# The entry of a cross attention reordered: three value groups into the loop's first tiles, nine heads of sums on the pooling path

## The chip, the cores and the metric

The kernel runs on one core of one Trainium2 chip. The metric is the device time of one execution in microseconds. The kernel before takes 214.47 us (median of three runs, 214.26 to 214.49).

## What is computed

Two layers of a small perceiver on x of shape (2, 128, 128), with a context of shape (2, 2048, 128), all in float32:

```python
x = x + softmax(ln(x) @ ctx^T) @ ctx             # stage A, softmax over the context
x = x + self_attention(ln(x))                    # stage B, 16 heads of 8
x = x + mx_quantised_linear(ln(x))               # stage C
# stage D: 16 heads of 8; the softmax runs over axis=1, the 128 QUERIES
q = ln(x) @ Wq + bq; k = ctx @ Wk + bk; v = ctx @ Wv + bv
sm = softmax(einsum('nlhd,nshd->nlhs', q, k) / sqrt(8), axis=1)
x = x + einsum('nlhs,nshd->nlhd', sm, v) @ Wo + bo
x = x + causal_linear_attention(ln(x))           # stage E
x = x + moe(ln(x))                               # stage F, 32 experts, top 8
```

The change lies at the end of stage C and in stage D. Since the softmax of stage D runs over the queries, each context position has its own maximum and sum for every head, and the reciprocal of a sum can be multiplied into the row of values of that position.

## The kernel before

The five engines run their own streams written out by hand (one function for each), which meet only at semaphores. Each engine carries out its stream in order, so a wait holds everything behind it on that engine.

**The entry of stage D** begins while stage C is still under way. `keys(k)` and `keys_rest(k)` make eight groups of transposed keys (512 context positions each); ScalarE and VectorE copy them to SBUF in two parts, and SyncE stores them to DRAM, from where each pair of tiles loads its keys again. `values(k)` (L1089) makes a group of 512 rows of values in one PSUM bank; `v_copy(k)` (L570, ScalarE) copies it to `vx`, and `bias_values(k)` (L501, GpSimd) adds the bias there. All eight value groups are made by TensorE before the loop: 0 to 3 between the small operations of stage C and of the layer norm, 4, 5 and 6 after the query projection, 7 after the first three scores. Groups 0 to 3 belong to batch 0, 4 to 7 to batch 1; a loop tile uses a quarter of a group.

Stage C ends with a transposition of `xn` (L1294), its copy by ScalarE (L650), the projection (L1303), and a layer norm: statistics on VectorE, the power on GpSimd (`layer_norm(3)`, L438), normalising on VectorE (L774), a transposition (L1075) and its copy (L552). Then come four query groups g (four heads each): projection (L1319), `queries_high` on ScalarE (L661), `qsel` on VectorE (L924), and the head masks, which three engines share: `qst` on VectorE (L929), `spread_queries` on ScalarE (L666), the fourth head on GpSimd (L510). `scores` of a group waits for all three.

**The loop** has 32 tiles t (16 for each batch), of four steps k = 4t to 4t + 3, one for each query group. For each k, TensorE makes the scores (L1341) in PSUM bank k % 6, VectorE takes the maxima over the queries (`maxima`, L935), TensorE subtracts them by a matmul into the same bank (`shift`, L1348), and ScalarE takes the exponential. For even k that is one ACTIVATE of 512 columns (`exps`, L689), whose sums are made elsewhere: GpSimd adds halves (L529) and quarters (L536), and VectorE reduces the rest (`sums`, L940). For odd k (`exps_heads`, L698) there are four ACTIVATEs of 128 columns, each followed by a read of the accumulator, which gives the head's sum. Two tiles later VectorE takes the reciprocals (L951), GpSimd scales the values (L522), and three tiles later TensorE applies them (`apply`, L1362, 16 matmuls).

TensorE's order in tile t is: shift(4t), scores(4t+3), shift(4t+1), scores(4t+4), apply(t-3), scores(4t+5), shift(4t+2), scores(4t+6), shift(4t+3). VectorE's: maxima(4t) to maxima(4t+2), sums(t-2), maxima(4t+3), reciprocals(t-2). ScalarE starts the loop when the eight `v_copy` are behind it. GpSimd adds the biases of groups 4 to 7 after tiles 3, 6, 9 and 12. After tile 15, VectorE masks the heads of batch 0 (L955) and apply(16) waits for that.

## Time and profile before

| | us |
|---|---|
| median of three runs | 214.47 |
| the profiled execution | 215.5 |
| its span | 213.7 |
| PE busy (share of the span) | 206.2 (96%) |
| DVE busy | 164.5 (77%) |
| ACT busy | 152.1 (71%) |
| POOL busy | 112.3 (53%) |
| largest lines of the chain that ended last | L698 13%, L1341 10%, L1362 8%, L1348 7% |

PE is TensorE (PEld its weight loads), DVE VectorE, ACT ScalarE, POOL GpSimd, SP SyncE. Busy time counts overlapping instructions once. The ends of an engine's instructions overlap the starts of the next, so that an engine's pace is read from starts. All times in the sections below count from the start of the span. The granted clock of TensorE is given as a share of full speed. The loop runs from about 66 to 164 us.

### The profile page before, as it was taken

The page shows a single profiled execution, that of the slowest core. Times are in us where ns is not written, and L with a number is a line of the kernel's source. Part 1 is how long each engine was busy: PE and PEld are TensorE (multiplying, and loading weights), DVE is VectorE, ACT ScalarE, POOL GpSimd, SP SyncE. Part 2 cuts the span into 40 slices and gives each one's busy share as a digit, 9 for nine tenths or more (in the row PEclk, how much of TensorE's full clock was granted, in tenths as well). Part 3 has the DMA queues.
Part 4 walks back from the last instruction along what each step waited for, and adds up shares of the span by engine and source line. Part 5 has one row for each costly group of instructions (what it writes and reads, how often), then busy time and mean ns, then how long its engine had stood idle before and what let it go on. Part 6 is the DMA issues. An engine that isn't in the chain of part 4 may idle for free.

```text
span 213.7 us, 5201 instructions
## 1 busy us (share of the span) xinstructions
PE 206.2 (96%) x1680; PEld 141.6 (66%) x1680; DVE 164.5 (77%) x378; ACT 152.1 (71%) x683; POOL 112.3 (53%) x168
## 2 busy tenths in 40 slices
PE   7999999999899899999999999999999999999995
PEld 6568973674896465566556556655666668778984
DVE  3385858569379989999999999999996476654754
ACT  2356166529689999999999999999997155375320
POOL 4770036300567689889897768787776160100000
PEclk9999999999999999999999999999999999999999
DMA  5945009955910354598799532421000000006910
GB/s 118 364 115 124 7 1 255 206 136 159 288 48 20 87 130 102 126 207 160 179 163 252 135 100 78 117 67 41 2 2 3 0 3 0 3 6 174 192 29 25
DMA packets 38488, 22.58 MB, mean 106 GB/s; under 512 B 4889, under 2 KB 37310, under 8 KB 38334
## 3 DMA queue, kind: packets, MB, share of 16 engines
q1 hardware_dynamic: 38318, 22.20, 42.7%
q8 instruction: 13, 0.21, 0.5%
q14 instruction: 13, 0.11, 0.2%
q10 hardware_dynamic: 144, 0.07, 0.1%
HBM read 17.63 MB, written 4.36 MB: 103 GB/s over the span
## 4 chain that ended last, share of the span: by engine, by line
PE 61%; ACT 20%; DMA 8%; issue 5%; DVE 2%; SPq 2%; POOL 1%; ACTq 0%; DVEq 0%
ACT arena L698 13%; PE PS L1341 10%; PE PS L1362 8%; PE PS L1348 7%; DMA big<-wscr 5%; ACT arena L689 4%; PE PS L1246 4%; PE PS L1146 3%; PE PS L1111 3%; PE PS L1089 3%; PE PS L1078 3%; PE PS L1506 2%; DMA cx<-in_ctx_dram 2%; PE PS L1432 2%; PE PS L1194 2%
## 5 line engine op out<-in xcount | busy, mean ns | idle before, releaser
L935 DVE TENSOR_REDUCE mD<-PS 128x4 fp32r<-128x512 f32 x128 | 82.8, 672 | 3.8 <-PE PS L1341 2.3
L698 ACT ACTIVATE arena<-PS 128x128 f32<-128x128 f32 x256 | 78.3, 461 | 0.0
L698 ACT ACTIVATION_READ_ACCUMULATOR arena<-PS 128x1 f32 x256 | 73.8, 394 | 0.0
L1341 PE MATMUL PS<-qst,kst 128*128 128x512 f32 x128 | 54.9, 433 | 1.2 <-ACT arena L698 1.0
L689 ACT ACTIVATE arena<-PS 128x512 f32<-128x512 f32 x64 | 49.0, 766 | 0.4 <-PE PS L1348 0.4
L529 POOL TENSOR_TENSOR half<-arena 128x512 f32<-128x512 f32 x31 | 39.8, 1283 | 13.7 <-ACT arena L689 13.4
L1348 PE MATMUL PS<-mD,minus_r 128*128 128x512 f32 x128 | 43.9, 382 | 0.3 <-DVE mD L935 0.3
L1341 PEld LDWEIGHTS PS<-qst,kst 128*128 128x128 f32 x128 | 23.8, 187 | 22.7 <-issue 8.9
L1362 PE MATMUL PS<-arena,vs 128*32 128x256 f32 x512 | 34.1, 385 | 0.1
L1348 PEld LDWEIGHTS PS<-mD,minus_r 128*128 128x128 f32 x128 | 24.0, 188 | 4.7 <-DVE mD L935 1.8
L438 POOL TENSOR_TENSOR rstd<-mv,mhalf 128x1 f32<-128x1 f32 x12 | 6.5, 552 | 34.9 <-DVE mv L763 34.8
L536 POOL TENSOR_TENSOR quart<-half 128x256 f32<-128x256 f32 x31 | 22.6, 730 | 0.1
L1362 PEld LDWEIGHTS PS<-arena,vs 128*32 128x32 f32 x512 | 13.4, 109 | 14.0 <-issue 7.5
L522 POOL TENSOR_TENSOR vs<-big,rz 128x128 f32<-128x128 f32 x32 | 13.1, 408 | 5.2 <-DVE rz L951 3.1
L738 ACT ACTIVATE arena<-PS,vcol 128x256 f32<-128x256 f32 (+1 forms) x17 | 8.1, 474 | 8.4 <-PE PS L1497 8.3
L501 POOL TENSOR_TENSOR big<-big,rowb 128x512 f32<-128x512 f32 x8 | 10.2, 1281 | 7.0 <-ACT big L570 7.0
L940 DVE TENSOR_REDUCE z<-quart 128x8 f32<-128x256 f32 x31 | 12.7, 410 | 0.3 <-POOL quart L536 0.3
L1032 DVE SCALAR_TENSOR_TENSOR arena<-PS,vcol,arena 128x256 f32<-128x256 f32 (+1 forms) x17 | 8.2, 483 | 5.2 <-ACT arena L738 5.2
L484 POOL TENSOR_TENSOR vm<-v,onesm 128x128 f32<-128x128 f32 x16 | 6.7, 457 | 6.5 <-DVE v L990 3.3
L1496 PE MATMUL PS<-xnT,cxT 128*128 128x256 f32 x32 | 9.7, 386 | 0.0
L1497 PE MATMUL PS<-xnT,cxT 128*128 128x256 f32 x32 | 9.5, 379 | 0.0
L1506 PE MATMUL PS<-wd,arena 128*128 128x128 f32 x64 | 8.9, 281 | 0.1
(216 smaller groups left out, 328.5 us busy)
## 6 DMA issues: line engine op xcount, KB each, us to landing
kst<-kscr SPq DMA_DIRECT2D x64, 128.0 KB, 3.0
kscr<-khi SPq DMA_DIRECT2D x8, 256.0 KB, 3.4
kscr<-arena SPq DMA_DIRECT2D x8, 256.0 KB, 3.6
big<-wscr SPq DMA_DIRECT2D x2, 640.0 KB, 9.5
cx<-in_ctx_dram SPq DMA_DIRECT2D x4, 256.0 KB, 4.6
cx<-in_ctx_dram SPq DMA_DIRECT2D x1, 1024.0 KB, 7.1
big<-wscr SPq DMA_DIRECT2D x2, 256.0 KB, 4.4
wxq<-in_L_xattn_Wq_dram SPq DMA_DIRECT2D x4, 64.0 KB, 4.0
```

The costliest lines, as they stand in the source:

```text
L501: nc.gpsimd.tensor_tensor(rows, rows, rowb[:, RB_XV:RB_XV + 1, :].broadcast_to([128, 4, D]), ALU.add).then_inc(v_biased_ready, 1)
L522: nc.gpsimd.tensor_tensor(vs[:, t % TSLOTS, :, :].rearrange("p g (h d) -> p (g h) d", h=GH), vx[:, t // NT, t % NT, :].rearrange("p (h d) ...
L529: nc.gpsimd.tensor_tensor(half[:, t % 2, :, :, :], ex[:, t % TSLOTS, 0:G:2, :, 0:T // 2], ex[:, t % TSLOTS, 0:G:2, :, T // 2:T], ALU.add). ...
L536: nc.gpsimd.tensor_tensor(quart[:, t % TSLOTS, :, :, :], half[:, t % 2, :, :, 0:T // 4], half[:, t % 2, :, :, T // 4:T // 2], ALU.add).the ...
L689: nc.scalar.activation(ex[:, t % TSLOTS, k % G, :, :].rearrange("p h t -> p (h t)"), PS[:, k % SBANKS, :], ACT.Exp, scale=SCALE).then_inc( ...
L698: last = nc.scalar.activation(ex[:, t % TSLOTS, k % G, h, :], PS[:, k % SBANKS, T * h:T * h + T], ACT.Exp, scale=SCALE, accum_out=z[:, t % ...
L935: v.tensor_reduce(mD[:, k % MSLOTS, :], PS[:, k % SBANKS, :].rearrange("p (h t) -> p h t", h=GH), AX.X, ALU.max).then_inc(d_max_ready, 1)
L940: v.tensor_reduce(z[:, t % TSLOTS, 0:G:2, :], quart[:, t % TSLOTS, :, :, :], AX.X, ALU.add).then_inc(d_sums_ready, 1)
L1341: mm(PS[:, k % SBANKS, :], kst[:, t // 2 % KPAIRS, G * (t % 2) + g, :], qst[:, t // NT, g, :, :].rearrange("p h t -> p (h t)"), start=True ...
L1348: mm(PS[:, k % SBANKS, :], minus_r[:, :], mD[:, k % MSLOTS, :, None].broadcast_to([128, GH, T]), start=False, stop=True, skip_group_check= ...
L1362: last = mm(PS[32 * g:32 * g + 32, heads_bank(t // NT, part), 2 * T * part:2 * T * part + 2 * T], vs[:, t % TSLOTS, g, :], ex[:, t % TSLOT ...
L1506: last = mm(PS[:, 6 + b, 0:D], hidden[:, n, T * b:T * b + T] if n else hidden[0:I + E, 0, T * b:T * b + T], wd[:, n - 1, :] if n else wds[ ...
```

## The change

GpSimd takes the power of `layer_norm(3)` ahead of `bias_values(0)`. The copy of stage C's transposed `xn` moves from ScalarE to VectorE, and TensorE's order there changes: half of `values(0)` ahead of the transposition, the last `keys_rest`, the other half and `values(1)` after the projection.

The query groups are taken in the order 0, 2, 1, 3, so that groups 0 and 1 go through `exps` and 2 and 3 through `exps_heads`. VectorE puts maxima(0) between the second and the third query group and maxima(1) between the third and the fourth. ScalarE puts `spread_queries(2)`, `v_copy(4)` and `spread_queries(3)` behind its first exponential.

TensorE makes value group 3's second half and group 4 between the first scores, and groups 5, 6 and 7 in tiles 0, 1 and 2 of the loop, half behind scores(4t+4) and half behind shift(4t+2). These three are copied and biased in one operation of VectorE (`loop_values`), which stands behind maxima(4t+3); GpSimd keeps the bias of groups 0 to 4 alone.

Nine heads instead of eight are summed by halves and quarters: the ninth, head 8, is the first of the odd step k % 4 = 1, and its accumulator is no longer read. SyncE's wait on the value rows, ahead of the small loads of stage F's weights, goes away; one ahead of `wg` comes in.

```diff
@@ -40,6 +40,8 @@
...
+GROUP = [0, 2, 1, 3]
+SUMMED = 9
@@ -48,8 +50,9 @@
...
-V_BIAS_TILES = [3, 6, 9, 12]
-V_BANK = [4, 5, 6, 4, 5, 4, 6, 7]
+V_BIAS_TILES = [3]
+V_BANK = [4, 5, 6, 4, 5, 7, 6, 7]
+V_LOOP = 5
@@ -385,7 +391,6 @@
...
-                    sp.wait_ge(v_rows_ready, CHUNKS)
@@ -399,6 +404,7 @@
...
+                    sp.wait_ge(v_loop_ready, CHUNKS - V_LOOP)
@@ -501,12 +507,12 @@
...
+            layer_norm(3)
             bias_values(0)
-            layer_norm(3)
             bias_values(1)
...
@@ -526,15 +534,16 @@
...
-                nc.gpsimd.tensor_tensor(half[:, t % 2, :, :, :], ex[:, t % TSLOTS, 0:G:2, :, 0:T // 2],
-                                        ex[:, t % TSLOTS, 0:G:2, :, T // 2:T], ALU.add).then_inc(d_halves_ready, 1)
+                summed = ex_heads[:, t % TSLOTS, 0:SUMMED, :]
+                nc.gpsimd.tensor_tensor(half[:, t % 2, :, :], summed[:, :, 0:T // 2],
+                                        summed[:, :, T // 2:T], ALU.add).then_inc(d_halves_ready, 1)
...
-                nc.gpsimd.tensor_tensor(quart[:, t % TSLOTS, :, :, :], half[:, t % 2, :, :, 0:T // 4],
-                                        half[:, t % 2, :, :, T // 4:T // 2], ALU.add).then_inc(d_quarters_ready, 1)
+                nc.gpsimd.tensor_tensor(quart[:, t % TSLOTS, :, :], half[:, t % 2, :, 0:T // 4],
+                                        half[:, t % 2, :, T // 4:T // 2], ALU.add).then_inc(d_quarters_ready, 1)
...
@@ -646,23 +655,19 @@
...
-            for k in range(1, 3):
-                v_copy(k)
...
-            v_copy(3)
+            v_copy(1)
...
@@ -672,11 +677,8 @@
...
-            spread_queries(2)
-            v_copy(4)
-            spread_queries(3)
-            for k in range(5, CHUNKS):
-                v_copy(k)
+            v_copy(2)
+            v_copy(3)
@@ -686,22 +688,31 @@
...
-                    last = nc.scalar.activation(ex[:, t % TSLOTS, k % G, h, :], PS[:, k % SBANKS, T * h:T * h + T],
-                                                ACT.Exp, scale=SCALE,
-                                                accum_out=z[:, t % TSLOTS, k % G, h:h + 1])
+                    if GH * g + h < SUMMED:
+                        nc.scalar.activation(ex[:, t % TSLOTS, g, h, :], PS[:, k % SBANKS, T * h:T * h + T],
+                                             ACT.Exp, scale=SCALE)
+                    else:
+                        last = nc.scalar.activation(ex[:, t % TSLOTS, g, h, :], PS[:, k % SBANKS, T * h:T * h + T],
+                                                    ACT.Exp, scale=SCALE,
+                                                    accum_out=z[:, t % TSLOTS, g, h:h + 1])
...
+                if u == 0:
+                    spread_queries(2)
+                    v_copy(4)
+                    spread_queries(3)
@@ -911,6 +922,8 @@
...
+            dve.wait_ge(c_xdT_psum_ready, 1)
+            v.tensor_copy(xnT[:, :, :], PS[:, 7, 0:B * T].rearrange("p (b t) -> p b t", b=B)).then_inc(c_xdT_ready, 1)
@@ -937,11 +953,12 @@
...
-                v.tensor_reduce(z[:, t % TSLOTS, 0:G:2, :], quart[:, t % TSLOTS, :, :, :], AX.X, ALU.add).then_inc(d_sums_ready, 1)
+                v.tensor_reduce(z_heads[:, t % TSLOTS, 0:SUMMED], quart[:, t % TSLOTS, :, :], AX.X, ALU.add).then_inc(d_sums_ready, 1)
...
@@ -956,12 +973,26 @@
...
+            def loop_values(k):
+                dve.wait_ge(kv_psum_ready, CHUNKS + k + 1)
+                v.tensor_tensor(vx[:, k // 4, 4 * (k % 4):4 * (k % 4) + 4, :],
+                                PS[:, V_BANK[k], :].rearrange("p (j d) -> p j d", j=4),
+                                rowb[:, RB_XV:RB_XV + 1, :].broadcast_to([128, 4, D]), ALU.add).then_inc(v_loop_ready, 1)
+            queries(0)
+            queries(1)
+            maxima(0)
+            queries(2)
+            maxima(1)
+            queries(3)
...
+                if t < CHUNKS - V_LOOP:
+                    loop_values(V_LOOP + t)
@@ -1287,16 +1318,13 @@
...
-            values(0)
-            keys_rest(CHUNKS - 1)
+            values(0, (0,))
...
-            residual(3, 0)
-            pe.wait_ge(k_low_act_ready, 5)
-            values(1, (0,))
-            residual(3, 1)
...
+                residual(3, b)
@@ -1304,34 +1332,33 @@
...
-            values(1, (1,))
+            keys_rest(CHUNKS - 1)
+            values(0, (1,))
+            pe.wait_ge(k_low_act_ready, 5)
+            values(1)
+            norm_T(2, (0,))
...
-            values(2)
+            values(2, (0,))
+            norm_T(2, (1,))
+            values(2, (1,))
...
-            norm_T(2, (0,))
...
-            norm_T(2, (1,))
-            values(3, (1,))
...
-            pe.wait_ge(v_rows_ready, 2)
-            values(4)
-            pe.wait_ge(v_rows_ready, 4)
-            values(5)
-            values(6)
...
@@ -1374,22 +1401,36 @@
...
-            for k in range(AHEAD):
-                scores(k)
-            values(7)
+            scores(0)
+            values(3, (1,))
+            scores(1)
+            pe.wait_ge(v_rows_ready, 2)
+            values(4)
...
-                scores(4 * t + 3)
-                shift(4 * t + 1)
+                if t == 0:
+                    scores(2)
+                    shift(1)
+                    scores(3)
+                else:
+                    scores(4 * t + 3)
+                    shift(4 * t + 1)
...
+                if t < CHUNKS - V_LOOP:
+                    if t == 2:
+                        pe.wait_ge(v_loop_ready, 1)
+                    values(V_LOOP + t, (0,))
...
+                if t < CHUNKS - V_LOOP:
+                    values(V_LOOP + t, (1,))
```

## Rows read from the trace of the kernel before

**Rows 1.** The page's costliest groups: count, busy us, mean ns, idle before.

```profile
L529 POOL TENSOR_TENSOR half<-arena 128x512 f32<-128x512 f32 x31 | 39.8, 1283 | 13.7 <-ACT arena L689 13.4
L536 POOL TENSOR_TENSOR quart<-half 128x256 f32<-128x256 f32 x31 | 22.6, 730 | 0.1
```

**Rows 2.** Busy time by stretch: PE, PEld, DVE, ACT, POOL; then PE clock, DMA.

```profile
84.00:96.00 12.00, 12.00 (x97) 7.29 (x96) 11.49 (x25) 12.00 (x74) 10.49 (x14) 1.00 0.73 168
69.00:75.00 6.00, 4.90 (x20) 2.63 (x24) 5.78 (x12) 6.00 (x39) 4.23 (x6) 1.00 0.33 87
```

**Rows 3.** Timeline, end of stage C: start us, length us, engine, line, operation, tiles.

```profile
52.46 0.62 DVE L910 SCALAR_TENSOR_TENSOR xn<-qt,rstd,qsc 128x128 f32<-128x128 f32 x2
52.96 1.16 PE L1089 MATMUL PS<-wxv,cxT 128*128 128x128 f32 x8
54.19 0.38 PE L1294 MATMUL PS<-ident,xn 128*128 128x128 f32 x2
55.45 0.39 ACT L650 COPY xnT<-PS 128x256 f32<-128x256 f32 x1
55.63 1.27 POOL L501 TENSOR_TENSOR big<-big,rowb 128x512 f32<-128x512 f32 x1 [7.01 <-ACT big L570]
55.88 0.71 PE L1303 MATMUL PS<-wT,xnT 128*128 128x128 f32 x4 [0.42 <-ACT xnT L650]
57.02 1.06 POOL L438 TENSOR_TENSOR rstd<-mv,mhalf 128x1 f32<-128x1 f32 x2
```

**Rows 4.** Timeline of the query groups and the values behind them.

```profile
60.77 0.48 DVE L924 SCALAR_TENSOR_TENSOR qsel<-PS,vcol,ehi 128x256 fp32r<-128x256 f32 x1 [1.42 <-ACT ehi L661]
61.20 2.84 PE L1089 MATMUL PS<-wxv,cxT 128*128 128x128 f32 x24
61.28 0.40 ACT L666 ACTIVATE qst<-qsel,mask 128x128 fp32r<-128x128 f32 x1
61.35 0.84 POOL L510 TENSOR_SCALAR qst<-qsel,mask 128x128 fp32r<-128x128 f32 x1 [2.02 <-DVE qsel L924]
```

**Rows 5.** Timeline of the loop's first tiles, single steps of several engines.

```profile
63.80 0.48 PE L1341 MATMUL PS<-qst,kst 128*128 128x512 f32 x1
64.31 4.29 DVE L935 TENSOR_REDUCE mD<-PS 128x4 fp32r<-128x512 f32 x7
...
66.15 0.60 ACT L689 ACTIVATE arena<-PS 128x512 f32<-128x512 f32 x1
...
66.79 0.21 ACT L698 ACTIVATION_READ_ACCUMULATOR arena<-PS 128x1 f32 x1
66.89 0.29 ACT L698 ACTIVATE arena<-PS 128x128 f32<-128x128 f32 x1
...
76.23 0.38 PE L1348 MATMUL PS<-mD,minus_r 128*128 128x512 f32 x1
76.65 0.75 ACT L689 ACTIVATE arena<-PS 128x512 f32<-128x512 f32 x1
```

**Rows 6.** The chain that ended last: start us, length us, what.

```profile
67.78 0.49 ACT arena L689
...
122.23 0.69 DVE mD L935
122.97 0.48 PE PS L1348
```

**Rows 7.** Timeline of TensorE: the starts of five of the 32 applies.

```profile
74.90 1.07 PE L1362 MATMUL PS<-arena,vs 128*32 128x256 f32 x16
...
120.48 1.07 PE L1362 MATMUL PS<-arena,vs 128*32 128x256 f32 x16
124.22 1.07 PE L1362 MATMUL PS<-arena,vs 128*32 128x256 f32 x16
...
130.21 1.07 PE L1362 MATMUL PS<-arena,vs 128*32 128x256 f32 x16
...
160.26 1.07 PE L1362 MATMUL PS<-arena,vs 128*32 128x256 f32 x16
```

More of the change, by code:

```diff
@@ L154, in perceiver @@
         mD = sb("mD", [128, MSLOTS, GH], F32R)
-        half = sb("half", [128, 2, 2, GH, T // 2])
-        quart = sb("quart", [128, TSLOTS, 2, GH, T // 4])
+        ex_heads = arena[:, 0:ESLOTS * 8 * T].rearrange("p (n h t) -> p n h t", n=TSLOTS, h=H)
+        half = sb("half", [128, 2, SUMMED, T // 2])
+        quart = sb("quart", [128, TSLOTS, SUMMED, T // 4])
         z = sb("z", [128, TSLOTS, G, GH])
+        z_heads = z[:, :, :, :].rearrange("p n g h -> p n (g h)")
         rz = sb("rz", [128, TSLOTS, G, GH])
@@ L502, in bias_values @@
                                         ALU.add).then_inc(v_biased_ready, 1)
+            layer_norm(3)
             bias_values(0)
-            layer_norm(3)
             bias_values(1)
-            for g in range(G):
-                gp.wait_ge(d_q_parts_ready, g + 1)
+            for i, g in enumerate(GROUP):
+                gp.wait_ge(d_q_parts_ready, i + 1)
                 nc.gpsimd.tensor_scalar(qst[:, 0, g, 3, :], qsel[:, 0, g, :].bitcast(F32), mask4[:, 3:4], None,
@@ L517, in scale_values @@
                 gp.wait_ge(d_rsums_ready, t + 1)
-                if t % 4 == 0:
+                if t % 4 == 0 and t // 4 < V_LOOP:
                     gp.wait_ge(v_biased_ready, t // 4 + 1)
+                elif t % 4 == 0:
+                    gp.wait_ge(v_loop_ready, t // 4 - V_LOOP + 1)
                 if t >= TSLOTS:
@@ L548, in _, with xnT_copy @@
         def _(act):
-            def xnT_copy(k):
-                for b in range(B):
+            def xnT_copy(k, batches=range(B)):
+                for b in batches:
                     act.wait_ge(xnT_psum_ready, B * k + b + 1)
@@ L648, in _, with queries_high, spread_queries @@
             v_copy(0)
-            act.wait_ge(c_xdT_psum_ready, 1)
-            nc.scalar.copy(xnT[:, :, :], PS[:, 7, 0:B * T].rearrange("p (b t) -> p b t", b=B)).then_inc(c_xdT_ready, 1)
-            for k in range(1, 3):
-                v_copy(k)
             xnT_copy(2)
-            v_copy(3)
+            v_copy(1)
             act.wait_ge(consts_dve_ready, 3)
-            def queries_high(g):
-                act.wait_ge(d_q_psum_ready, g + 1)
-                nc.scalar.activation(ehi[:, g, :], PS[:, g, 0:B * T], ACT.Identity, bias=vcol_odd[:, g:g + 1],
+            def queries_high(i):
+                g = GROUP[i]
+                act.wait_ge(d_q_psum_ready, i + 1)
+                nc.scalar.activation(ehi[:, g, :], PS[:, i, 0:B * T], ACT.Identity, bias=vcol_odd[:, g:g + 1],
                                      scale=oddq[:, 0:1]).then_inc(d_q_high_ready, 1)
-            def spread_queries(g):
-                act.wait_ge(d_q_parts_ready, g + 1)
+            def spread_queries(i):
+                g = GROUP[i]
+                act.wait_ge(d_q_parts_ready, i + 1)
                 nc.scalar.activation(qst[:, 0, g, 2, :], qsel[:, 0, g, :].bitcast(F32),
@@ L693, in exps_heads @@
                 t, k = u // 2, 2 * u + 1
+                g = GROUP[k % G]
                 act.wait_ge(d_shifted_ready, k + 1)
@@ L921, in _, with queries @@
             v.tensor_scalar(vcol_odd[:, :], vcol[:, V_XQ:V_XQ + G], oddq[:, 0:1], None, ALU.mult).then_inc(consts_dve_ready, 1)
-            for g in range(G):
-                dve.wait_ge(d_q_high_ready, g + 1)
-                v.scalar_tensor_tensor(qsel[:, :, g, :], PS[:, g, 0:B * T].rearrange("p (b t) -> p b t", b=B),
+            def queries(i):
+                g = GROUP[i]
+                dve.wait_ge(d_q_high_ready, i + 1)
+                v.scalar_tensor_tensor(qsel[:, :, g, :], PS[:, i, 0:B * T].rearrange("p (b t) -> p b t", b=B),
                                        vcol[:, V_XQ + g:V_XQ + g + 1],
@@ L957, in heads_out @@
                                 ALU.mult).then_inc(d_heads_masked, 1)
+            def loop_values(k):
[9 more added lines that the diff above has]
+            queries(3)
             for t in range(TILES):
-                for k in range(4 * t, 4 * t + 3):
+                for k in range(max(4 * t, 2), 4 * t + 3):
                     maxima(k)
@@ L1295, in _ @@
             last.then_inc(c_xdT_psum_ready, 1)
-            residual(3, 0)
-            pe.wait_ge(k_low_act_ready, 5)
-            values(1, (0,))
-            residual(3, 1)
+            for b in range(B):
+                residual(3, b)
             pe.wait_ge(c_xdT_ready, 1)
@@ L1354, in apply @@
                 if t == 0:
[L1355 removed]
+                    pe.wait_ge(v_loop_ready, 2)
                 if t == NT:
[L1357 removed]
+                    pe.wait_ge(v_loop_ready, CHUNKS - V_LOOP)
                 if t == NT:
```

33 lines of the change are left out of this document (17 added, 16 removed).

## The prediction

> **What bounds the kernel now.** I read the page's shares first: TensorE is busy 96% of the span, ScalarE 71%, VectorE 77%, so that no engine alone explains 213.7 us, and the stages have to be read one by one. The stretches show the loop: from 84 to 96 us TensorE and ScalarE are busy 12.00 of 12.00 us and VectorE 11.49 [rows 2]. Three engines are within 5% of each other, and relief on one shifts the end to the next. The starts of the applies give the pace. From apply(0) at 74.90 to apply(28) at 160.26 there are 28 tiles in 85.36 us; one of them is 0.75 too long (120.48 to 124.22, 3.74 instead of 2.99), where batch 1 begins, and the last lacks one scores matmul (0.22). That leaves (85.36 - 0.75 + 0.22) / 28 = 3.03 us for a tile. The two tiles behind the long one, where ScalarE has just had a pause, take 5.99 together (124.22 to 130.21) [rows 7]. So TensorE alone needs 2.99, and ScalarE, with slightly more than that, sets 3.03. Before apply(0), from 69 to 75 us, TensorE is busy only 4.90 of 6.00 us and ScalarE all of it [rows 2]: there ScalarE sets the pace, and VectorE runs ahead of it, seven maxima one behind the other from 64.31 on, one each (4.29 - 0.69) / 6 = 0.60 us [rows 5].
>
> In the entry, the end of stage C and the layer norm form one chain from VectorE's last `xn` (53.08) over the transposition (54.19), ScalarE's copy (55.45) and the projection (55.88) to the powers (57.02) [rows 3], and on to the first query group (60.77) and its masks (GpSimd's, 61.35 + 0.84 = 62.19, is the last) [rows 4]. The first scores start only at 63.80 [rows 5], since 24 value matmuls (2.84 us) stand ahead of them [rows 4].
>
> **The end of stage C.** A value group takes 8 matmuls at 0.11 us, half a group 0.45, plus 0.1 where the operand type changes [rows 3, 4]. With half a group ahead of it the transposition starts at 52.96 + 0.45 + 0.1 = 53.51 and ends at 53.89. VectorE is free then. Its copy of 256 columns isn't in the trace. A maximum over 512 from PSUM takes 0.69, 0.39 without 256 columns at 0.60 / 512 us each [rows 5]; an operation of two operands over 256 takes 0.48 [rows 4]. I take 0.41. Projection at 53.95 + 0.41 + 0.06 = 54.42 instead of 55.88: **1.46 us earlier**. `keys_rest(7)` and its copy come about 1 us later, but SyncE's queue of stores is that long. The order of power and bias gives nothing by itself: the bias ends at 56.90 and the power starts at 57.02 today [rows 3]. In the new order `v_copy(0)` comes later than the power, and a bias in front would cost about 2 us. So the order is needed to keep the 1.46, no gain beyond.
>
> **First scores.** All steps up to `qsel(0)` shift by 1.46 to 1.5: 59.3, GpSimd's mask from 59.87 to 60.71 (its second bias ends at about 59.7 and just doesn't delay it). One half group of values fits in meanwhile. Scores(0) at 60.75 instead of 63.80: **3.05 us earlier**.
>
> **Tile 0.** From here I follow each stream by these steps: scores to maxima 0.51 [rows 5]; maxima to shift 0.74 [rows 6]; shift to exponential 0.42 [rows 5]; maxima 0.60 each; a query group 0.86 on VectorE, of it 0.51 to `qsel`'s end and 0.35 behind; GpSimd's mask 0.84 [rows 4]; exponential 0.49 [rows 6], four heads 1.02 (half a tile less 0.49); one matmul of 512 columns 0.22, 0.3 behind the values. VectorE: maxima(0) 61.26, `queries(2)` 61.87, maxima(1) 62.73, `queries(3)` 63.33. TensorE: scores(1) 61.6, values(4) to 62.7, shift(0) 62.74, exponential 63.24 (now 66.15 [rows 5]). Scores(2) needs `spread_queries(2)`, which ScalarE does only behind that exponential: 63.73 + 0.40 [rows 4], scores(2) at 64.2. ScalarE's copy and second spread end at 64.9; shift(1) 64.44, scores(3) 64.98, scores(4) 65.2, half a value group to 65.87, scores(5), shift(2) 66.18, the other half to 66.85 and its drain to 67.0. ScalarE waits 0.7 and 0.5 us here.
>
> **The wait that is added.** `loop_values(5)` holds VectorE until both halves of value group 5 are made: VectorE is done with maxima(3) at 66.1 and waits to 67.06. Behind it stands maxima(4), for which its scores have been ready since 65.7, and for maxima(4) wait shift(4) and the next exponential. The operation isn't in the trace; nearest is one of VectorE over 512 columns from PSUM (0.69, pace 0.60) [rows 5], the bounds are 0.39 (half the columns) and GpSimd's 1.27 for the same addition [rows 3]; I take 0.60. So maxima(4) at 67.66, exponential k = 4 at 68.8. In tiles 1 and 2 this closes a ring, counted from maxima(4t): shift(4t) 0.74, maxima(4t+1) to shift(4t+1) 1.34, scores(4t+4) to 1.55, half group to 2.2, scores(4t+5), shift(4t+2) at 2.5, half group with drain to 3.35, `loop_values` 3.4 to 4.0, and the next maxima. **A tile takes 4.0 us instead of 3.0**: maxima(8) at 71.66, and 0.15 more for the reciprocals, maxima(12) at 75.83. VectorE's lead, which filled the pipe before, never forms. Shift(12) 76.56, shift(13) 77.16, scores(16), apply(0) at 77.7 instead of 74.90: **2.8 us later**, though ScalarE started 2.9 us earlier.
>
> **The rest of the loop.** One accumulator read of eight goes, 0.10 us of a tile on ScalarE (66.79 to 66.89) [rows 5]; bounds 0 and 0.21. ScalarE then needs less than TensorE, and the tile falls to TensorE's 2.99: 28 x 0.04 = **1.1 us** back. VectorE's reduction grows by 32 columns, 0.04, against 0.51 us of slack in 12 [rows 2]. GpSimd's two additions grow by an eighth, (1.283 + 0.730) / 8 = 0.25 us of a tile [rows 1]; with `scale_values` it needs about 2.7 of 2.99. Its one remaining late bias (1.28, after tile 3) makes the sums of tile 4 some 0.5 late on VectorE, whose maxima have 0.44 to spare: 0.1 us. At the end ScalarE isn't behind any more: 0.25 us less. SyncE's small loads come earlier, behind the last stores of keys and ahead of the spreads and key loads, which wait for later work anyway.
>
> **Sum:** +2.80 - 1.10 - 0.25 + 0.10 = +1.55 us: the profiled execution 215.5 to 217.05 (span 213.7 to 215.25). Its time lies 1.0 us above the median of the runs, and the same difference there gives 214.47 + 1.55 = **216.0 us**.
>
> **A rule on the clock.** From 69 to 75 us TensorE works 82% of the time at a granted clock of 1.00, 2.4 GHz [rows 2]. The Trainium skill (TensorE: Matmul & The Clock Gate, Part 1: The HAM clock gate) says that the slow clock is the default and that activity releases it, so that an idler TensorE falls back to half. With tiles of 4.0 us it works 2.65 us of each (8 x 0.22 + 0.89), 66%. That is a share lower than this row shows, and gives the last rival below.
>
> **Rivals.**
> 1. VectorE's hold is no loss: values finish early enough, and ScalarE sets the entry. Exponential 0 comes 2.9 us earlier, 1.1 us of inserted work goes on top, and four tiles win 0.1 each: -2.2; with 1.1 us of loop and end the change is -3.3: **211.2 us**. For it: TensorE has 1.1 us idle in 6 before apply(0). Against: the order of the streams. Chance 0.06.
> 2. The ring is shorter than I add it up, 3.5 us a tile (a saving of 1.0), and the loop later runs at ScalarE's 2.955, not 2.99 (another 1.0): -0.45, **214.0 us**. For it: the 2.99 contains small gaps after the applies that may be waits. Against: they are the same in each tile. Chance 0.18, a third of it without a measurable difference.
> 3. The loop gains nothing, since TensorE's alternation, or GpSimd with 2.7 us of work and its waits, holds a tile at 3.03: 216.0 + 1.3 = **217.3 us**. It decides if the sums come later than VectorE's slack of 0.44 in every tile. Chance 0.12.
> 4. The clock halves in tiles 0 to 2: 2.65 us of matmuls take 5.3, three tiles 1.3 us longer than 4.0 each: **219.9 us**. Chance 0.02.
>
> My forecast has 0.62, its own range 215.0 to 217.0. A measurement here can tell 0.2%, 0.43 us, from no change. Slower by more: 0.60 + 0.12 + 0.02 = 0.74. Faster by more: 0.06 + 0.13 = 0.19. Within: 0.07. The range takes in rivals 2 and 3 and the bounds of `loop_values` (-0.6 to +2.0) in part: 213.3 to 217.6.
>
> **What would show it.** Right: first scores near 60.8, VectorE idle before `loop_values` by about 1 us in tiles 0 and 1, exponentials 4 and 8 some 4.0 us apart, apply(0) near 77.7, then 2.99 a tile. Wrong: apply(0) ahead of 75, or maxima running one behind the other from tile 0; a tile of 3.03 later on would speak for rival 3, a granted clock under 1.00 between 60 and 78 us for rival 4. The first step that would make me wrong is the ring of 4.0 us.

## The result

Five timed runs of the changed kernel have a median of 217.94 us (217.41 to 218.09), the kernel before in the same rounds 214.49 (214.26 to 215.09). The ratio of the two is 1.0119, with a 95% interval of 1.0081 to 1.0156: the change makes the kernel slower. On the median of before the ratio is +2.55 us, 217.0 us. The profiled execution took 217.94 us with a span of 216.2, against 215.5 and 213.7: 2.5 us more. The two medians alone would give 1.016, just over the interval's top. In the later rounds, on three chips with 17 to 23 runs each, the kernel before had medians of 214.97 to 215.34, and by these 217.94 is 1.012 to 1.014 times as long, inside the interval. The forecast was +1.55 us.

The page of the changed kernel says little by its shares. First come the busy us of each engine with its share and instructions, then the shares of the chain that ended last, then the two additions of GpSimd (busy us, mean ns, idle before them).

```profile
PE 205.7 (95%) x1680; PEld 142.2 (66%) x1680; DVE 168.1 (78%) x382; ACT 149.5 (69%) x647; POOL 114.9 (53%) x165
...
PE 81%; DMA 8%; DVE 3%; ACT 3%; SPq 2%; issue 2%; POOL 1%; DVEq 0%; ACTq 0%
...
L538 POOL TENSOR_TENSOR half<-arena 128x576 f32<-128x576 f32 x31 | 43.9, 1416 | 7.6 <-ACT arena L691 7.6
L545 POOL TENSOR_TENSOR quart<-half 128x288 f32<-128x288 f32 x31 | 24.7, 796 | 0.1
```

The additions grew by (1416 - 1283) + (796 - 730) = 199 ns a tile [rows 1], and ScalarE is busy 2.6 us less than before. Neither tells where 2.5 us went; the streams do. This is the timeline of the changed kernel at the end of stage C and in tile 0 (start us, length us, engine, line, operation, tiles, idle before and its releaser).

```profile
54.02 0.42 DVE L926 COPY xnT<-PS 128x256 f32<-128x256 f32 x1 [0.46 <-PE PS L1324]
54.50 0.38 PE L1331 MATMUL PS<-wT,xnT 128*128 128x128 f32 x1
55.63 0.55 POOL L444 TENSOR_TENSOR rstd<-mv,mhalf 128x1 f32<-128x1 f32 x1 [6.93 <-DVE mv L774]
59.90 0.84 POOL L516 TENSOR_SCALAR qst<-qsel,mask 128x128 fp32r<-128x128 f32 x1 [0.20 <-DVE qsel L939]
60.98 0.47 PE L1368 MATMUL PS<-qst,kst 128*128 128x512 f32 x1 [0.62 <-issue]
...
63.53 0.60 ACT L691 ACTIVATE arena<-PS 128x512 f32<-128x512 f32 x1 [1.01 <-PE PS L1375]
64.52 0.47 PE L1368 MATMUL PS<-qst,kst 128*128 128x512 f32 x1 [1.10 <-DVE qst L944]
```

The projection starts 1.38 us earlier than in [rows 3], the first scores 2.82 and the first exponential 2.62 earlier than in [rows 5]. The next lines show what the forecast calls the ring: VectorE waits for TensorE's value matmuls, these stand behind shifts that wait for VectorE's maxima, and the next maxima stand behind VectorE's wait. They are VectorE's timeline from 67 us on, and behind it the first matmuls of apply(0) and apply(28).

```profile
67.38 0.69 DVE L978 TENSOR_TENSOR big<-PS,rowb 128x512 f32<-128x512 f32 x1 [0.88 <-PE PS L1120]
67.99 2.48 DVE L951 TENSOR_REDUCE mD<-PS 128x4 fp32r<-128x512 f32 x4
71.41 0.69 DVE L978 TENSOR_TENSOR big<-PS,rowb 128x512 f32<-128x512 f32 x1 [0.95 <-PE PS L1120]
72.02 1.88 DVE L951 TENSOR_REDUCE mD<-PS 128x4 fp32r<-128x512 f32 x3
75.45 0.69 DVE L978 TENSOR_TENSOR big<-PS,rowb 128x512 f32<-128x512 f32 x1 [0.59 <-PE PS L1120]
76.21 0.63 DVE L951 TENSOR_REDUCE mD<-PS 128x4 fp32r<-128x512 f32 x1
...
78.14 0.42 PE L1389 MATMUL PS<-arena,vs 128*32 128x256 f32 x4
162.43 0.42 PE L1389 MATMUL PS<-arena,vs 128*32 128x256 f32 x4
```

Each of the three `loop_values` is preceded by an idle VectorE, released by TensorE's value matmuls (L1120), and behind each stand the maxima. Their first ones start at 67.99, 72.02 and 76.21: tiles of 4.03 and 4.19 us where the kernel before had no such wait. So all that the entry had won is gone at apply(0), 78.14 against 74.90 [rows 7]: **+3.24 us**. From there to apply(28) the changed kernel takes 84.29 us where before took 85.36: **-1.07 us**. Its steps are 2.98 to 3.01, but for the one at the change of batch (3.72) and the last (2.77). The stretches say the same: busy time of PE, PEld, DVE, ACT, POOL, then PE's granted clock, DMA share and GB/s.

```profile
66.00:78.00 12.00, 9.10 (x49) 6.38 (x47) 9.57 (x18) 9.38 (x47) 6.67 (x8) 1.00 0.24 55
84.00:96.00 12.00, 12.00 (x97) 7.25 (x96) 11.78 (x25) 12.00 (x70) 11.17 (x14) 1.00 0.52 138
```

From 66 to 78 us no engine is busy more than 9.57 of 12: nothing is the bound but the order of the work. The next lines are waits of the stretch from 60 to 78 us (engine, line, waited for; us in total, times, longest). VectorE's wait in `loop_values` is a small item there, and the waits that stand behind it are larger:

```profile
PEld PS L1375 <- DVE mD L951: 5.0, 6, 1.5
ACT arena L691 <- PE PS L1375: 2.6, 5, 1.0
DVE big L978 <- PE PS L1120: 2.4, 3, 1.0
```

TensorE's shifts wait 5.0 us for maxima, ScalarE's exponentials 2.6 us for shifts. Read by sizes alone, these rows would accuse the maxima; these are late because VectorE waited 2.4 us in front of them.

### The profile page after: what moved, and what is told of

Same layout as the page of the kernel before. It is cut to its first block, busy times and chain, and to the rows that moved or that the text cites. A ratio compares the mean times of both kernels' runs of the same rounds, so it can differ in the third digit from the quotient of the medians.

```text
span 216.2 us, 5165 instructions
## 1 busy us (share of the span) xinstructions
PE 205.7 (95%) x1680; PEld 142.2 (66%) x1680; DVE 168.1 (78%) x382; ACT 149.5 (69%) x647; POOL 114.9 (53%) x165
## 4 chain that ended last, share of the span: by engine, by line
PE 81%; DMA 8%; DVE 3%; ACT 3%; SPq 2%; issue 2%; POOL 1%; DVEq 0%; ACTq 0%
PE PS L1368 16%; PE PS L1389 15%; PE PS L1375 13%; DMA big<-wscr 5%; PE PS L1277 3%; PE PS L1120 3%; PE PS L1177 3%; PE PS L1142 3%; PE PS L1109 3%; PE PS L1547 2%; DMA cx<-in_ctx_dram 2%; PE PS L1473 2%; PE PS L1225 2%; PE PS L1170 2%; SPq L418 1%
## 5 line engine op out<-in xcount | busy, mean ns | idle before, releaser
L705 ACT ACTIVATE arena<-PS 128x128 f32<-128x128 f32 x224 | 60.1, 302 | 0.9 <-PE PS L1375 0.9
L1368 PE MATMUL PS<-qst,kst 128*128 128x512 f32 x128 | 54.2, 425 | 1.8 <-DVE qst L944 1.1
L705 ACT ACTIVATION_READ_ACCUMULATOR arena<-PS 128x1 f32 x224 | 52.0, 236 | 0.0
L538 POOL TENSOR_TENSOR half<-arena 128x576 f32<-128x576 f32 x31 | 43.9, 1416 | 7.6 <-ACT arena L691 7.6
L1375 PE MATMUL PS<-mD,minus_r 128*128 128x512 f32 x128 | 44.9, 386 | 3.2 <-DVE mD L951 3.2
L691 ACT ACTIVATE arena<-PS 128x512 f32<-128x512 f32 x64 | 39.0, 610 | 4.2 <-PE PS L1375 4.1
L545 POOL TENSOR_TENSOR quart<-half 128x288 f32<-128x288 f32 x31 | 24.7, 796 | 0.1
L956 DVE TENSOR_REDUCE z<-quart 128x9 f32<-128x288 f32 x31 | 13.8, 446 | 0.8 <-POOL quart L545 0.6
L702 ACT ACTIVATE arena<-PS 128x128 f32<-128x128 f32 x32 | 9.9, 308 | 0.0
L1120 PEld LDWEIGHTS PS<-wxv,cxT 128*128 128x128 f32 x64 | 9.0, 192 | 1.0 <-ACT arena L574 0.4
```

The lines of the kernel that those rows point to most:

```text
L538: nc.gpsimd.tensor_tensor(half[:, t % 2, :, :], summed[:, :, 0:T // 2], summed[:, :, T // 2:T], ALU.add).then_inc(d_halves_ready, 1)
L545: nc.gpsimd.tensor_tensor(quart[:, t % TSLOTS, :, :], half[:, t % 2, :, 0:T // 4], half[:, t % 2, :, T // 4:T // 2], ALU.add).then_inc(d_q ...
L691: nc.scalar.activation(ex[:, t % TSLOTS, GROUP[k % G], :, :].rearrange("p h t -> p (h t)"), PS[:, k % SBANKS, :], ACT.Exp, scale=SCALE).th ...
L702: nc.scalar.activation(ex[:, t % TSLOTS, g, h, :], PS[:, k % SBANKS, T * h:T * h + T], ACT.Exp, scale=SCALE)
L705: last = nc.scalar.activation(ex[:, t % TSLOTS, g, h, :], PS[:, k % SBANKS, T * h:T * h + T], ACT.Exp, scale=SCALE, accum_out=z[:, t % TSL ...
L956: v.tensor_reduce(z_heads[:, t % TSLOTS, 0:SUMMED], quart[:, t % TSLOTS, :, :], AX.X, ALU.add).then_inc(d_sums_ready, 1)
```

## The experiments

The ratios compare with the kernel before on the same chip. For the position of a step I use the starts in each profiled execution, one for each kernel. The stages ahead of the change vary a little between these: stage C's last `xn` (VectorE) starts at 52.46 in the kernel before, at 52.55 in the changed one, and at 52.34 to 52.98 in the others. Differences of a few tenths between two kernels are therefore read from distances within one execution where that is possible. "Stage E" below is the shift of its first projection against before, which reads what entry and loop together did:

```profile
169.75 1.13 PE L1411 MATMUL PS<-xnT,wT 128*128 128x256 f32 x4 [0.35 <-ACT xnT L552]
171.89 1.13 PE L1452 MATMUL PS<-xnT,wT 128*128 128x256 f32 x4 [0.35 <-ACT xnT L561]
```

The first line is the kernel before, the second the changed one: +2.14 us.

### The wait alone: loop_values one tile later

```diff
                 for k in range(max(4 * t, 2), 4 * t + 3):
                     maxima(k)
+                    if k == 4 * t + 1 and 1 <= t <= CHUNKS - V_LOOP:
+                        loop_values(V_LOOP + t - 1)
...
                 maxima(4 * t + 3)
-                if t < CHUNKS - V_LOOP:
-                    loop_values(V_LOOP + t)
```

> The changed kernel with loop_values(5), (6), (7) moved on VectorE alone, from behind maxima(3), (7), (11) to behind maxima(5), (9), (13), where both halves of the values have been made for some time. Everything else is as in the changed kernel. Theory (VectorE's wait for the value halves closes the ring that makes tiles of 4.0 us): VectorE waits no more, exponential 4 comes when ScalarE's heads of tile 0 are done (68.9 instead of 69.2), and from there ScalarE sets 2.96 a tile, so apply(0) at about 74.5 instead of 78.1 and the kernel 3.6 us faster than the changed one: 1.0 to 1.5 us faster than the kernel before (0.993 to 0.996 of it). Rival (the time is lost by what stands behind ScalarE's first exponential and by the maxima between the query groups, so in tile 0): tiles 1 and 2 stay near 4.0 us or the late start moves on, and the kernel stays within 1 us of the changed one (1.008 or more of before).

Measured: 214.69 us against 215.06, ratio 0.9989 (0.9964 to 1.0014), span 212.7. VectorE's timeline, with apply(0) and apply(1) on TensorE:

```profile
65.01 2.67 DVE L951 TENSOR_REDUCE mD<-PS 128x4 fp32r<-128x512 f32 x4 [0.57 <-PE PS L1368]
67.59 0.68 DVE L978 TENSOR_TENSOR big<-PS,rowb 128x512 f32<-128x512 f32 x1
68.19 2.47 DVE L951 TENSOR_REDUCE mD<-PS 128x4 fp32r<-128x512 f32 x4
...
74.81 1.07 PE L1389 MATMUL PS<-arena,vs 128*32 128x256 f32 x16
78.26 1.07 PE L1389 MATMUL PS<-arena,vs 128*32 128x256 f32 x16
```

The same instructions in another order leave no idle time on VectorE (busy 12.00 of 12.00 us from 66 to 78), and apply(0) comes 3.33 us earlier than in the changed kernel. The wait, and not the work that was put into the tiles, made the ring. The size was expected larger (apply(0) 74.5 and 1.0 to 1.5 us faster than the kernel before, 0.993 to 0.996): apply(0) is 0.3 later than that, and the interval shows no difference from the kernel before. Of the 3.33 us some is given back at once: the step to apply(1) is 3.45 instead of 2.99, since VectorE, without a pause from 66 us on, is now the bound of the first tiles. The step behind GpSimd's one late bias is 3.10 here, where it is 3.01 in the changed kernel. At apply(28) 2.84 us are left, and stage E is at -0.69.

### ScalarE's spread ahead of the first exponential

```diff
             v_copy(3)
+            spread_queries(2)
...
                 if u == 0:
-                    spread_queries(2)
                     v_copy(4)
```

> The changed kernel with spread_queries(2) ahead of ScalarE's first exponential instead of behind it; loop_values stays where it is. Theory: scores(2) no longer wait for ScalarE and come at 63.6 instead of 64.5 (GpSimd's mask is next), scores(3) wait for the third spread and come 0.3 to 0.4 earlier, tile 0 gets 0.4 us shorter, tiles 1 and 2 stay at 4.0: 0.4 us faster than the changed kernel. Rival (the order of the spreads is what makes the entry slow): 2 us or more faster, with tiles 1 and 2 near 3.0.

Measured: 217.56 us against 215.34, ratio 1.0103 (1.0058 to 1.0147), stage E +2.47, where scores(0) already starts 0.39 us later (61.37), with stage C's last `xn` 0.43 later. Scores(2) comes 2.77 us behind scores(0) instead of 3.54, but scores(0) to apply(0) takes 17.06 us instead of 17.16: 0.1 of the 0.4 expected. Scores(3) comes 0.1 nearer to scores(0) where 0.3 to 0.4 was expected, and tiles 1 and 2 stay 4.0 us. With the ring in place, an earlier start of scores(2) is hardly passed on. By the times alone this kernel isn't shown to differ from the changed one.

> Both: loop_values one tile later, behind maxima(4t+1), and spread_queries(2) ahead of the first exponential. With loop_values later, VectorE worked without a pause from maxima(8) to maxima(17) (tiles of 2.9 + 0.6 us), so it bounds the first tiles. Theory: it starts on maxima(2) 0.5 us earlier and all behind it too, so apply(0) at 74.3 instead of 74.8, about 1.2 us ahead of the kernel before at the end of the loop (0.994 of it). Rival (GpSimd's masks or ScalarE set the start of tile 1): no difference from the version with loop_values later alone.

Both edits together: 214.60 us against 215.34, ratio 0.9944 (0.9914 to 0.9974), stage E -0.41; scores(0) to apply(0) is 13.76 us against 13.87 with the first edit alone. Once more 0.1, where 0.5 was expected. Its interval overlaps that of the first edit alone, so it isn't shown to be better than that one. Scores(0) was 0.39 later here, as stage C's last `xn` was 0.38 later, ahead of the change.

### What the ninth head gives

```diff
-SUMMED = 9
+SUMMED = 8
```

> The changed kernel with eight heads summed by halves and quarters instead of nine; every odd step reads four accumulators again. Theory: the ninth head takes ScalarE's work in a tile below TensorE's 2.99 us, so without it the tiles from apply(0) on go back to 3.03 and the kernel is 1.1 us slower than the changed one (about 3.6 us, 1.017 of before); the starts of exponentials in tiles 1 to 3 don't change. Rival (GpSimd's and VectorE's longer operations cost more than the accumulator read gives): the kernel is as fast as the changed one or faster.

Measured: 217.86 us against 215.06, ratio 1.0148 (1.0108 to 1.0188). Apply(0) stays (78.21) and apply(28) moves to 163.26: 85.05 us for the 28 tiles, 0.76 more than in the changed kernel. The forecast had put the loop's whole 1.1 us here. The 0.76 rests on the two traces: the interval of the ratio overlaps that of the changed kernel (1.0081 to 1.0156).

The counterpart is the kernel before with the new group order and nine summed heads, and nothing else:

```diff
+GROUP = [0, 2, 1, 3]
+SUMMED = 9
```

> The kernel before with the ninth head (and the order 0, 2, 1, 3 of the query groups that it needs) alone; the end of stage C, the value groups, the spreads and the maxima stay as before. Theory: apply(0) stays at 74.9, each tile from there takes 2.99 instead of 3.03, and the kernel is 1.1 us faster than before (0.995), so all that the changed kernel loses, 3.2 us at apply(0), comes from the rest. Rival (the loop's gain needs the other entry, which leaves ScalarE without arrears): less than 0.5 us.

Measured: 213.80 us against 215.34, ratio **0.993** (0.990 to 0.9961), stage E -1.18 where 1.1 was expected, though put together otherwise: apply(0) was to stay and the loop to give all of it. These are its first maxima on VectorE, its applies, and one of GpSimd's late biases:

```profile
64.19 6.77 DVE L947 TENSOR_REDUCE mD<-PS 128x4 fp32r<-128x512 f32 x11
74.49 1.07 PE L1376 MATMUL PS<-arena,vs 128*32 128x256 f32 x16
...
92.44 1.07 PE L1376 MATMUL PS<-arena,vs 128*32 128x256 f32 x16
95.54 0.64 PE L1376 MATMUL PS<-arena,vs 128*32 128x256 f32 x8
...
159.12 1.07 PE L1376 MATMUL PS<-arena,vs 128*32 128x256 f32 x16
...
88.68 1.29 POOL L505 TENSOR_TENSOR big<-big,rowb 128x512 f32<-128x512 f32 x1
```

28 tiles take 84.63 us, 0.73 less than before. Apply(0) comes 0.41 earlier: 0.12 of this lies ahead of the change (stage C's last `xn` at 52.34), and the other 0.29 fits three tiles that ScalarE sets, with an accumulator read of 0.10 less in each. The steps are 2.98 to 3.01 (but for the change of batch and the last), but 92.44 to 95.54 takes 3.10, and two others like it (101.52 to 104.62, 110.60 to 113.72). Each of the three begins 3.76 us behind the start of one of GpSimd's biases at 88.68, 97.76 and 106.84; behind the first, at 79.62, the step is 3.00. So three late biases cost 0.11 us each, 0.33 together. The other kernels bear this out: with the three later biases back in the changed kernel (next section) three steps are 3.08 to 3.10, and in the two kernels with one of them (at the end of this part) one is, 3.11 and 3.09. With this the loop's -1.07 has two parts that both experiments give alike: **nine heads -0.73 to -0.76, late biases gone from GpSimd -0.31 to -0.34** (84.63 to 84.29 the one way, 85.36 to 85.05 the other).

### The entry of the loop as before, the rest changed

The constants `V_LOOP = 8` and the old `V_BANK` and `V_BIAS_TILES`, the old places of the second and third spread, of the later copies and of the maxima, and on TensorE:

```diff
-            values(3, (0,))
+            values(3)
+            pe.wait_ge(v_rows_ready, 2)
+            values(4)
+            pe.wait_ge(v_rows_ready, 4)
+            values(5)
+            values(6)
```

> The changed kernel with the entry of stage D as before: value groups 3 to 7 where they were, all copied by ScalarE and biased by GpSimd, the maxima behind all query groups, the second and third spread ahead of the first exponential. What is left of the change is the end of stage C (order, VectorE's copy, power ahead of bias), the order of the query groups and the ninth head. Theory: the first scores come 1.46 us earlier than before (near 62.4), nothing is given back, the loop saves 1.1 us: 2.5 us faster than the kernel before (0.988). Rival (the gain at the end of stage C is lost in the entry anyway, since GpSimd's masks or ScalarE's copies end last): only the loop's 1.1 us, 0.995.

Measured: 214.52 us against 215.06, ratio 0.9972 (0.9941 to 1.0003), stage E -0.88, apply(0) 74.86: not shown to be faster than the kernel before, where 0.988 was expected. The first scores come at 64.05, where 62.4 was expected: the end of stage C gave nothing here. ScalarE and TensorE in this kernel:

```profile
61.61 0.57 ACT L579 COPY big<-PS 128x512 f32<-128x512 f32 x1
62.24 2.05 PE L1117 MATMUL PS<-wxv,cxT 128*128 128x128 f32 x16 [0.40 <-ACT big L579]
64.05 0.94 PE L1370 MATMUL PS<-qst,kst 128*128 128x512 f32 x3
```

Values(5) needs the bank that group 3 holds, and ScalarE empties it only at 61.61. The value work that earlier had filled the waits of stage C now stands behind them, ahead of the first scores: group 3 is not where it was before, as the expectation has it, but behind the query projection, so that 32 value matmuls stand there instead of 24 [rows 4]. This run says nothing of what the earlier end of stage C is worth in another entry, only that it is worth nothing where a group of values more stands between it and the scores.

### The order of power and bias

```diff
+            bias_values(0)
             layer_norm(3)
-            bias_values(0)
```

> The changed kernel with GpSimd's power behind bias_values(0) again, as before the change. Theory: with stage C's end 1.46 us earlier and v_copy(0) later, the bias runs from 56.7 to 58.0, the power starts at 58.0 instead of 55.6, and the whole entry comes 2.3 us later: 2.3 us slower than the changed kernel (1.023 of before). Rival (the order makes no difference, as the rows of before show it: there the bias ends 0.12 us ahead of the power): within 0.3 us of the changed kernel.

Measured: 220.46 us against 215.06, ratio 1.0261 (1.0226 to 1.0295), stage E +5.72. First scores come at 64.50, 3.52 later than in the changed kernel, where 2.3 was expected. First the timeline, then the stretches of this kernel (columns of the stretches as above):

```profile
57.88 1.06 POOL L444 TENSOR_TENSOR rstd<-mv,mhalf 128x1 f32<-128x1 f32 x2
58.93 0.47 PE L1106 MATMUL PS<-ident,xn 128*128 128x128 f32 x1 [2.21 <-DVE xn L785]
```

```profile
56.70:58.90 2.20, 0.02 (x1) 0.00 (x0) 0.41 (x1) 0.00 (x0) 2.20 (x3) 1.00 1.01 284
58.90:61.10 2.20, 2.17 (x10) 2.17 (x11) 0.94 (x4) 0.86 (x3) 0.05 (x1) 0.52 0.56 145
61.10:63.60 2.50, 2.50 (x12) 2.10 (x11) 0.70 (x2) 1.47 (x4) 1.42 (x2) 0.74 0.05 13
```

The power starts at 57.88 instead of 55.63, 2.25 us later (about 2.3 were foreseen). The rest is TensorE's clock: after it had run no matmul for 2.21 us, the granted clock is 0.52 in the next 2.2 us and 0.74 in the 2.5 behind them, so most of that time was at 1.2 GHz. To keep the wait and take only the clock away, I put ten matmuls of no use into the gap:

```diff
+            for _ in range(10):
+                mm(PS[:, 1, 0:T], ident[:, :], ident[:, :], start=True, stop=True)
             norm_T(2, (0,))
```

> The version with the power behind the bias (3.5 us later at the first scores than the changed kernel) with ten spare matmuls of TensorE, 2.2 us, in the gap ahead of the transposition of the normalised rows; their results aren't used. Theory: of those 3.5 us, 2.3 are GpSimd's bias ahead of the power and 1.2 the granted clock, which stood at 0.52 and 0.74 of full speed from 58.9 to 63.6 us, behind 2.2 us without a matmul. With the spare matmuls the clock stays at 1.00, and the first scores come 2.3 us later than in the changed kernel. Rival (the spare matmuls only delay, the clock is no cause): 3.5 us or more.

```profile
56.70:58.90 2.20, 2.20 (x22) 2.20 (x20) 0.29 (x1) 0.02 (x1) 2.10 (x3) 1.00 1.03 286
58.90:61.10 2.20, 2.20 (x16) 1.85 (x15) 1.06 (x5) 1.02 (x3) 0.46 (x2) 1.00 0.66 166
```

Measured: 219.79 us against 215.34, ratio 1.0204 (1.0163 to 1.0245), stage E +4.52, first scores 63.34. The clock stays at 1.00, and the first scores are 2.36 us later than in the changed kernel and 1.16 earlier than without the matmuls. Counted from stage C's last `xn` in each execution (52.55 in the changed kernel, 52.49 and 52.62 in these two), the bias costs 2.29 us and the clock 1.29. The power ahead of the bias is therefore needed for everything that the new end of stage C gives, and by more than the forecast's "about 2 us".

### Two kernels with two late groups and no wait on VectorE

The first takes the result of the first experiment further: only groups 6 and 7 of the values in the loop (`V_LOOP = 6`), group 5 in front of it, all four query groups ahead of the maxima, spreads and copies ahead of the first exponential, `loop_values` behind maxima(4t+1) of the next tile, and the end of stage C and the nine heads as changed.

```diff
-V_BIAS_TILES = [3]
-V_LOOP = 5
+V_BIAS_TILES = [3, 6]
+V_LOOP = 6
...
-            queries(0)
-            queries(1)
-            maxima(0)
-            queries(2)
-            maxima(1)
-            queries(3)
+            for i in range(G):
+                queries(i)
```

> A version built from what the runs showed: the changed kernel's end of stage C and ninth head; only value groups 6 and 7 in the loop (tiles 0 and 1), their loop_values one tile later behind maxima(4t+1); all query groups ahead of the maxima, both spreads and v_copy(2) to (5) ahead of the first exponential, value groups 3, 4 and 5 between the query projection and the first scores. Theory: VectorE is done with the query groups at about 62.8 instead of 64.2 (kernel before), TensorE reaches the first scores at 62.4, the first exponential comes at 64.2 instead of 66.15, VectorE's two added operations (1.2 us) fit into its lead, and ScalarE sets the first tiles: apply(0) near 73.2, the kernel 1.3 to 1.9 us faster than the one with nine heads alone, 2.5 to 3 us faster than before (0.987). Rival (the sum of the work in front of apply(0) bounds the entry, on VectorE or TensorE, so that an earlier start is waited away): apply(0) at 74.5 or later, as with nine heads alone.

Measured: 212.97 us against 214.97, ratio **0.9914** (0.9885 to 0.9944): faster than the kernel before, and its interval lies wholly below that of the changed kernel. Its first scores, first maxima and apply(0):

```profile
62.58 0.94 PE L1367 MATMUL PS<-qst,kst 128*128 128x512 f32 x3
63.10 1.89 DVE L951 TENSOR_REDUCE mD<-PS 128x4 fp32r<-128x512 f32 x3
...
73.91 1.07 PE L1388 MATMUL PS<-arena,vs 128*32 128x256 f32 x16
```

The first scores come 1.60 us **later** than in the changed kernel, apply(0) 4.23 us earlier. Expected were 0.987, 1.3 to 1.9 us less than with nine heads alone, and apply(0) at 73.2. Apply(0) was 0.7 later, and the interval overlaps that of nine heads alone (0.990 to 0.9961): this kernel isn't shown to be faster than that one.

The second keeps the old end of stage C: it is the nine-heads kernel with groups 6 and 7 made in tiles 0 and 1.

> The version with nine heads alone, with value groups 6 and 7 moved into tiles 0 and 1 and loop_values for them behind maxima(5) and maxima(9); the end of stage C stays as before. Theory: VectorE's query groups end at 64.2 as before, so the first maxima can't come earlier; only TensorE's 0.9 us of value group 7 between scores(2) and shift(0) and ScalarE's two copies go, the first exponential comes 0.6 us earlier and apply(0) 0.5 us: 0.5 us faster than nine heads alone. Together with the version that also has the new end of stage C, the difference is what that end is worth: 1 us or more. Rival (VectorE's 1.2 us cost more than the copies give): as fast as nine heads alone or slower.

Measured: 214.08 us against 214.97, ratio 0.997 (0.9948 to 0.9993), apply(0) 75.02, stage E -0.82. That is 0.5 later at apply(0) than nine heads alone, where 0.5 earlier was expected: the rival named there was right. Its first maxima and apply(0):

```profile
64.21 3.67 DVE L950 TENSOR_REDUCE mD<-PS 128x4 fp32r<-128x512 f32 x6
75.02 1.07 PE L1386 MATMUL PS<-arena,vs 128*32 128x256 f32 x16
```

The scores did start earlier here than with nine heads alone, at 62.93 instead of 63.67, but the first maximum did not (64.21 against 64.19), since VectorE's query groups end there. From it to apply(0) both kernels with two late groups take 10.81 us (64.21 to 75.02, 63.10 to 73.91), and nine heads alone 10.30. So the two late groups cost 0.51 us on this way, and they pay in these kernels only where VectorE's first maximum comes earlier by more than that. Between the two kernels, which differ in the end of stage C and its order of values, all of the 1.11 us at apply(0) is there at the first maximum already; that is what the new end of stage C gives in an entry that can use it. Counted from stage C's last `xn` (52.49 and 52.79) it is 1.41, near the 1.46 of the forecast.

## Why the prediction held and where it missed

The mechanism was the one forecast: an entry that starts about 3 us earlier and loses more than that to a wait which was put in front of the maxima. The size fell short, and one term failed. By its steps:

- **End of stage C.** VectorE's copy has a length of 0.42 (0.41 taken); the projection starts at 54.50 (54.42). As foreseen.
- **First scores.** 60.98 instead of 60.75. GpSimd's mask started at 59.90 (59.87) and ended at 60.74, and the scores came 0.24 behind its end, where the forecast had left 0.04. This handover is the largest part of what the entry missed; it stays in every step behind it.
- **Tile 0.** Shift(0) 62.95 (62.74), exponential 63.53 (63.24), scores(2) 64.52 (64.2): the distances from the first scores hold to 0.1. Scores(2) waits for ScalarE's spread behind the exponential, as foreseen, but this wait costs only 0.1 us at apply(0).
- **The wait.** VectorE idle 0.88, 0.95 and 0.59 us; from the start of `loop_values` to the next maximum it is 0.61 (0.60 taken), and the bounds of 0.39 and 1.27 weren't needed. Maxima(4), (8) and (12) at 67.99, 72.02 and 76.21 (67.66, 71.66, 75.83): the ring is 4.03 and 4.19 us where 4.00 and 4.17 were worked out. Apply(0) is +3.24 instead of +2.80: of the 0.44, 0.23 come from the first scores, 0.10 from tile 0, 0.05 from the ring and 0.06 from the way from maxima(12) to the apply.
- **The loop.** -1.07 against -1.10. The tile falls to TensorE's pace, as foreseen, but the explanation was incomplete, and that the size fits is in part luck: the accumulator read that goes is worth 0.75, and 0.33 comes from late biases that GpSimd no longer makes, a term that the forecast had priced once as a cost and never as a saving. The 3.03 us of before was a mean: its steps alternate between about 2.99 and 3.09 (applies at 74.90, 77.89, 80.98, 83.97), and in the long ones TensorE's weight loads for the scores wait for ScalarE, seven times from 75 to 120 us (us in total, times, longest):

```profile
PEld PS L1341 <- ACT arena L698: 2.9, 7, 0.4
```

From 79 to 123 us the changed kernel has one such wait. The step behind the one bias that is left is 3.01, so it costs next to nothing where 0.10 was forecast.
- **The tail.** -0.25 was forecast and nearly nothing came: apply(28) is 2.17 later than before and stage E 2.14. This step failed. The chain that ended last shows why, first in before, then in the changed kernel (start us, length us, what):

```profile
163.07 0.80 ACT arena L698 x7
164.99 1.07 PE PS L1362 x16
```

```profile
165.24 2.96 PE PS L1389 x48
```

In before ScalarE was behind at the end, as the forecast says, and the last apply waited for it by way of the reciprocals and the scaled values. In the changed kernel ScalarE isn't behind any more, but TensorE then has its last three applies to do one behind the other. Relief on one engine was taken up by the next.
- **Behind it.** +1.55 was forecast for the whole, +2.14 had come by stage E, and +2.5 at the end. The same chain shows the last part, again first in before and then in the changed kernel:

```profile
194.88 10.62 DMA big<-wscr
```

```profile
197.02 10.94 DMA big<-wscr
```

The load starts 2.14 later and takes 0.32 longer. From the start of stage E to the end of the span it is 43.03 us in the nine-heads kernel, 43.95 in before and 44.36 in the first kernel with two late groups, with the same instructions there. What makes it vary was not tested and stays open, so it isn't shown that these 0.32 us come from the change. They are part of the measured time and weren't part of any term of the forecast.

Of the rivals, the first (VectorE's hold is no loss, 211.2 us) falls: its entry is what the first experiment made by moving the wait, and even then apply(0) only came back to where it had been. The second (a ring of 3.5 us) falls by the distances of the maxima; its loop of 2.955 too, since the steps are 2.98 to 3.01. The third (no gain in the loop) falls by -1.07, though its cause is there in a small form: three of four late biases do cost 0.11. The fourth, the clock, falls as well: TensorE was busy 9.10 of 12.00 us between 66 and 78, less than in [rows 2] though more than the forecast's 66%, at a granted clock of 1.00 throughout. Where the clock did fall, TensorE had run no matmul for 2.21 us in a row, and it cost 1.16 us by the first scores of the two executions (1.29 counted from stage C's last `xn`). The Trainium skill (TensorE: Matmul & The Clock Gate, Part 1: The HAM clock gate) has the clock go back to half when TensorE idles. By that rule a pause is what matters here, and the runs agree: waits of at most 1.5 us in the first tiles of the changed kernel left the clock at 1.00, and behind the one of 2.21 us it stood at 0.52.

The forecast erred mostly in one direction. The entry's small delays (0.44), the tail (0.22, since -0.03 came of -0.25) and the load at the end (0.32) lay on the same side; the loop and its one bias gave 0.07 more than forecast. That is 0.91 us, which is what was missing: 2.46 - 1.55. So the forecast time of 216.0 lies just below the measured interval of 216.2 to 217.8 (ratio times 214.47), and the median of the five runs, 217.94, a little above the range given.

## What to carry to other kernels

Before an operation with a wait is put into an in-order queue, write down what stands behind it, and follow that once round until it comes back to what the operation waits for; if the loop closes and is longer than each engine's own work, the tile takes the time of the loop, and all engines show idle time at once, as from 66 to 78 us here. Moving the consumer one tile later, behind work that is ready anyway, took the wait away at no cost in instructions. Judge an entry by the first result that leaves the pipe, not by its first start: the kernel with two late groups and the new end of stage C started its scores 1.6 us later than the changed one and its applies 4.2 us earlier. And keep a small change by itself in mind as a yardstick: nine heads alone gave 0.993, and no larger edit here is shown to beat it.

## What the runs showed of the hardware

- After 2.21 us without a matmul TensorE's granted clock was 0.52 in the next 2.2 us and 0.74 in the 2.5 behind; with ten spare matmuls in the gap it stayed at 1.00, and the first scores came 1.16 us earlier. Between 66 and 78 us of the changed kernel, with waits of at most 1.5 us, it was 1.00.
- From the end of GpSimd's mask to the matmul that waits for it 0.24 us pass in the changed kernel (60.74 to 60.98), and 0.21 with the bias first (64.29 to 64.50) and with both edits together (61.12 to 61.33).
- An addition of VectorE over 512 columns from PSUM with a broadcast row takes 0.69 us, and the next instruction starts 0.61 behind its start; a maximum over the same columns has 0.69 and 0.60 [rows 5].
- GpSimd's additions grew with their columns: 1283 to 1416 ns for 512 to 576, 730 to 796 for 256 to 288.
